# Two cross-attention and feed-forward layers on one core: the mixture-of-experts feed-forward computes the two chosen experts of each token in 92 slot tiles, with rows scattered to and gathered from DRAM, in place of all eight experts

## The chip, the cores and the metric

The kernel runs on one core of a Trainium2 chip. The metric is device time in microseconds (us), the median of the runs shown; lower is better. The engines are TensorE (PE; its weight loads are PEld), VectorE (DVE), ScalarE (ACT), GpSimd (POOL) and SyncE (SP), and 16 DMA engines move data between DRAM and SBUF. A "q" behind an engine's name (SPq) is its sequencer, which issues its DMAs and does its register work.

## The reference

Input `x` is 4 x 1024 tokens of 256 values, the context 4 x 77 rows of 192. Four blocks are added to `x` one after the other: a cross-attention with 16 heads, a quantised feed-forward, a second cross-attention with 16 heads of 64 (attention 2), and a mixture of eight experts. Only the last is computed in another way after the change:

```python
gate_logits = jnp.einsum('bsd,ed->bse', x, Wg) + bg        # x layer-normed, 8 experts
gate_scores = jax.nn.softmax(gate_logits, axis=-1)
topk_scores, topk_idx = jax.lax.top_k(gate_scores, 2)
expert_outputs = jnp.einsum('bsd,eod->bseo', x, W) + b      # W: 8 x 256 x 256
selected = jnp.take_along_axis(expert_outputs, topk_idx[..., None], axis=2)
output = jnp.sum(selected * topk_scores[..., None], axis=2)
...
x = x + ffn(layernorm(x))
```

## The kernel before

The 4096 tokens are 32 tiles of 128 (`NT = 32`), which stay in SBUF as `xs` (128 partitions x 32 x 256, f32). The stages run one after the other over these tiles: attention 1 with the quantised feed-forward behind it (0 to about 600 us of the profile), then the block in `finish`, in which three stages overlap: the down product of the feed-forward (`down`), attention 2 (`att`, function `attention1`) and the mixture of experts (`experts`, function `moe`). Each engine has a program of its own. Every stage gives one generator per engine, which yields after each step, and `finish` writes out by hand how many steps of which stage an engine runs in turn. Between engines there are semaphores.

**Attention 2.** In step t, TensorE transposes the probabilities of tile t (L1316), computes the scores of tile t+2 in four groups of four heads (L1297, three products of high and low parts in fp32r), transposes the normed rows of tile t+3 (L1346) and multiplies the probabilities of tile t with the values (L1367, 30 matmuls of 256 columns). VectorE takes the maxima (L1516), the row sums (L1500), low parts (L1524, L1494, and for the next batch's keys and values L565 and L578) and the statistics of two layer norms (L1561 to L1588). ScalarE makes the exponentials (L1388) and copies out of PSUM (L1380, L1416, L1421). GpSimd divides the probabilities by their sums (L1466), takes powers for the norms (L1459) and adds the result to `xs` (L1477, L1479). SP loads the next batch's keys and values and, once, the expert weights (L1638, L1644 to L1648). In the last steps the expert weights are transposed and split in high and low parts (`MoeWeights`).

**Mixture of experts.** For every token tile TensorE computes all eight experts, two in each matmul of 512 columns: four times six matmuls (L2490), six because x and the weights are split in high and low parts. Beside them stand the gate's logits (L2514), a transpose of the gates (L2526), a transpose of the next rows (L2538) and the bias product (L2551). VectorE picks the two largest logits, makes a mask of gates that is zero for the other six experts, and adds four experts' results times their gates to `xs` (L2638); ScalarE weighs the other four (L2566) and GpSimd adds those up (L2606, L2609). VectorE adds that sum (L2672) and the bias (L2705). The steady part is a hardware loop of two tiles (`pipeline`). SP writes two finished tiles per DMA (L2625).

## Time and profile before

| | |
|---|---|
| three runs | 1108.68, 1114.12, 1115.22 us; median 1114.12 |
| span of the profiled execution, first to last instruction | 1105.0 us |
| busy: PE, DVE, ACT, POOL | 94%, 85%, 63%, 42% of the span |
| mean granted TensorE clock | 0.975 of full speed |
| attention 2 and what overlaps it | about 600 to 889 us |
| mixture of experts alone | 889 to 1105 us |

The profile gives no time of its own for the execution besides its span: 1105.0 us from the first to the last instruction. The median of the runs is 9.1 us above it and the fastest run 3.7 us; this is start and end around the instructions, and the spread of the runs. Durations below come from this one execution. A duration is not the time between two starts: matmuls, and operations of VectorE and ScalarE, overlap their neighbours by up to 0.15 us, so the starts in a row of the timeline say what one more of them costs.

### The profile page before, as it was taken

To read this page: it belongs to the slowest core of one execution; us is meant where nothing else is said; L and a number is where in the kernel's file an instruction comes from. 1 tells how busy PE (TensorE), PEld (TensorE's weight loads), DVE (VectorE), ACT (ScalarE), POOL (GpSimd) and SP (SyncE) were. 2 spreads that over 40 slices of the span, in tenths; PEclk is the share of its full clock that TensorE was granted. 3 is DMA by queue.
4 is the path that set the end of the run, shared out by engine and by line. 5 is a ranking of instruction groups with operands and counts; after the bars stand their busy time and mean duration, and the time that the engine had idled before them with its cause. 6 is when DMAs were issued, how large, how long until landed. Compare 5 with 4: busy or idle time off the path is not lost.

```text
span 1105.0 us, 21065 instructions
## 1 busy us (share of the span) xinstructions
PE 1033.4 (94%) x6538; PEld 878.6 (80%) x6538; DVE 939.7 (85%) x2538; ACT 697.5 (63%) x1848; POOL 467.2 (42%) x527
## 2 busy tenths in 40 slices
PE   7999999998899989787899999999999899999997
PEld 6877878886687756444799999999999878788886
DVE  6899998887776799888667899999988798888885
ACT  2767777674455889678877677777777523333333
POOL 2345454432000588544001366666565543333443
PEclk9999999999899999789899999999999999999999
...
GB/s 286 6 1 2 1 1 1 1 2 7 117 115 152 170 280 239 220 349 347 108 1 53 125 51 48 1 49 49 49 1 1 1 11 19 19 19 19 19 19 29
DMA packets 49783, 82.67 MB, mean 75 GB/s; under 512 B 4359, under 2 KB 35423, under 8 KB 49695
## 3 DMA queue, kind: packets, MB, share of 16 engines
...
## 4 chain that ended last, share of the span: by engine, by line
PE 40%; DVE 7%; issue 2%; ACT 2%; POOL 1%; DMA 1%; DVEq 0%; POOLq 0%; ACTq 0%
PE m_ps L2490 12%; PE a_ps L1297 9%; PE a_ps L1367 9%; PE f_ps L2391 4%; PE a_ps L1316 3%; PE m_ps L2514 1%; DMA k_raw<-vw_scratch 1%; PE a_ps L1346 1%; DVE m_xl L2699 1%; PE m_ps L2538 1%; DVE a_sm L1500 0%; ACT f_oq L2373 0%; DVE a_PTl L1524 0%; DVE a_mx L1516 0%; DVE m_g L2686 0%
## 5 line engine op out<-in xcount | busy, mean ns | idle before, releaser
L1388 ACT ACTIVATE a_U<-a_ps,a_mx 128x80 f32<-128x80 f32 x512 | 125.0, 332 | 23.6 <-DVE a_mx L1516 20.6
L1459 POOL TENSOR_TENSOR a_xrs<-a_xve,mhalf 128x1 f32<-128x1 f32 x32 | 31.5, 985 | 150.0 <-DVE a_xve L1588 150.0
L2606 POOL TENSOR_TENSOR m_half<-m_half 128x512 f32<-128x512 f32 x32 | 41.1, 1283 | 117.1 <-ACT m_half L2566 117.1
L1466 POOL TENSOR_TENSOR a_U<-a_U,a_rc 128x1280 f32<-128x1280 f32 x32 | 74.6, 2333 | 35.5 <-DVE a_rc L1506 35.5
L2573 ACT ACTIVATE m_ex<-m_ls 128x8 f32<-128x8 f32 x32 | 6.7, 209 | 131.1 <-DVE m_ls L2662 131.1
L2490 PE MATMUL m_ps<-m_wh,m_xh 128*128 128x512 f32 x256 | 85.6, 415 | 0.0
L2490 PE MATMUL m_ps<-m_wh,m_xl 128*128 128x512 f32 x256 | 80.0, 393 | 0.0
L2490 PE MATMUL m_ps<-m_wl,m_xh 128*128 128x512 f32 x256 | 79.7, 392 | 0.0
L984 PEld LDWEIGHTS a_ps<-vals,a_PT 128*128 128x128 f32 x640 | 76.4, 192 | 2.0 <-issue 0.4
L1516 DVE TENSOR_REDUCE a_mx<-a_ps 128x4 f32<-128x320 f32 x128 | 60.0, 470 | 19.7 <-PE a_ps L1297 19.6
L1098 DVE TENSOR_SCALAR a_U<-a_ps 128x320 f32<-128x320 f32 x128 | 59.2, 483 | 20.5 <-PE a_ps L891 11.6
L984 PE MATMUL a_ps<-vals,a_PT 128*128 128x34 f32 (+1 forms) x640 | 74.2, 273 | 0.0
L2249 POOL TENSOR_SCALAR f_sg<-f_sg 128x1024 f32<-128x1024 f32 x24 | 30.9, 1287 | 102.0 <-ACT f_sg L2136 101.7
L2638 DVE SCALAR_TENSOR_TENSOR xs<-m_ps,m_g,xs 128x256 f32 (+1 forms) x128 | 61.2, 478 | 11.7 <-PE m_ps L2490 9.1
L1060 POOL TENSOR_TENSOR a_xrs<-a_xve,mhalf 128x1 f32<-128x1 f32 x32 | 21.4, 669 | 109.5 <-DVE a_xve L1174 109.5
L1047 ACT ACTIVATE a_U<-a_U,a_mx 128x80 f32<-128x80 f32 x256 | 67.6, 346 | 0.0
L1297 PE MATMUL a_ps<-k_high,a_xnT 128*128 128x320 f32 x256 | 63.9, 331 | 3.2 <-ACT a_U L1388 3.2
L1380 ACT CAST a_PT<-a_ps 128x512 fp32r<-128x512 f32 (+1 forms) x96 | 46.1, 518 | 31.2 <-PE a_ps L1316 31.1
L1043 ACT ACTIVATE a_U<-a_U 128x640 f32<-128x640 f32 x32 | 23.6, 737 | 65.1 <-POOL a_U L1068 65.1
L1068 POOL TENSOR_TENSOR a_U<-a_U,a_mx 128x320 f32<-128x320 f32 x64 | 45.7, 718 | 30.6 <-DVE a_mx L1103 30.6
L1297 PE MATMUL a_ps<-k_low,a_xnT 128*128 128x320 f32 x256 | 58.4, 309 | 0.0
L1297 PE MATMUL a_ps<-k_high,a_xnl 128*128 128x320 f32 x256 | 58.3, 309 | 0.0
...
## 6 DMA issues: line engine op xcount, KB each, us to landing
up_scratch<-f_ub SPq DMA_DIRECT2D x24, 512.0 KB, 3.0
f_ul<-up_scratch SPq DMA_DIRECT2D x24, 512.0 KB, 5.6
...
h_scratch<-f_hh SPq DMA_DIRECT2D x8, 512.0 KB, 2.7
h_scratch<-f_hl SPq DMA_DIRECT2D x8, 512.0 KB, 3.1
```

What stands on the lines that cost most here:

```text
L984: last = pe.matmul(PV[:, h0 * E0:(h0 + nh) * E0], PTs[t.p][:, j, :], pr.vals[:].rearrange("p b s e -> p (b s e)")[:, bass.ds(t.batch * (NS ...
L1047: last = act.activation(v, v, ACT.Exp, bias=mx[nxt.p][:, h:h + 1])
L1068: pool.tensor_tensor(v, v, mx[a.p][:, 4 * g:4 * g + 4].unsqueeze(2).broadcast_to([P, 4, KP]), ALU.add).then_inc(s_sh, 1)
L1098: dve.tensor_scalar(U[a.p][:, g * QW:(g + 1) * QW], S[sb[g]][:, 0:QW], CLAMP, -CLAMP, ALU.min, ALU.max).then_inc(s_clip, 1)
L1297: last = pe.matmul(bank(a, g)[:, 0:QW], x_[a.p][:, k, :], k_[a.batch % 2][:, k, g * QW:(g + 1) * QW], start=(n == 0), stop=(n == 3 * KT - 1))
L1367: last = pe.matmul(Y[:, 0:D], p_[t.p][:, j, :], v_[:, j, :], start=(n == 0), stop=(n == 3 * NJ - 1))
L1380: act.copy(PTs[t.p][:, js[0]:js[-1] + 1, :].rearrange("p j n -> p (j n)"), R[k][:, 0:len(js) * P]).then_inc(s_PTe, 1)
L1388: last = act.activation(U[a.p][:, h * KP:(h + 1) * KP], bank(a, g)[:, (h % 4) * KP:(h % 4 + 1) * KP], ACT.Exp, bias=mx[a.p][:, h:h + 1])
L1466: pool.tensor_tensor(heads(U[a.p]), heads(U[a.p]), rc[a.p][:].unsqueeze(2).broadcast_to([P, H, KP]), ALU.mult).then_inc(s_N, 1)
L1516: dve.tensor_reduce(mx[a.p][:, 4 * g:4 * g + 4], bank(a, g)[:, 0:QW].rearrange("p (h k) -> p h k", k=KP), AX.X, ALU.max, negate=True).then ...
L2490: last = pe.matmul(o_, x_[a.p][:, k, :], w_[:, k, cols], start=(n == 0), stop=(n == 3 * KT - 1))
L2638: dve.scalar_tensor_tensor(xt(t), X[e // 2][:, (e % 2) * D:(e % 2 + 1) * D], g[t.p][:, e:e + 1], xt(t), ALU.mult, ALU.add).then_inc(s_acc, 1)
```

## The change

The gate is computed during attention 2, by a new class `Routing` (L1700 on). For each token tile, three steps behind attention 2's result, VectorE takes statistics and normed rows (`choices`), TensorE transposes them (`turn`) and multiplies them with the gate's weights in f32 (`logits`), and SP writes the normed rows to DRAM (`store`, L1917) and reads them back (`reload`, L1925). The tiles stand in four groups of 8, 10, 8 and 6 (`GROUPS`). When a group is complete, VectorE finds both experts of all its tokens, their gates, and a slot number for each (token, expert) pair by a chain of 28 small operations (`top_two`, `slots`) with a running count by TensorE between them (`ranks`). A group's slots are sorted by expert, each expert rounded up to tiles of 128, which takes at most 2n + 7 slot tiles for n token tiles: 23, 27, 23 and 19, 92 in all (`SLOTS`). GpSimd scatters every row to its two slots in DRAM by two indirect DMAs per token tile (`send`, L1911).

The stage `moe` (L2773 on) then runs over the 92 slot tiles: SP loads four slot tiles in a DMA, TensorE transposes the tile of slot i+3 (`turn`) and multiplies that of slot i with the one expert whose offset stands in a register (`product`: a bias product and six matmuls of 256 columns), ScalarE and VectorE split x in high and low (`high`, `low`), ScalarE copies the result out (`result`), and SP writes two results per DMA. For every token tile GpSimd gathers its two result rows per token by two indirect DMAs (`fetch`, L2993) into one of six buffers, VectorE adds both times their gates (`combine`), and SP writes the tile out (`leave`). All slot tiles' rows in DRAM, 92 x 128 rows of 1 KB, are first filled with zeros by four DMAs of ScalarE in step 3 of attention 2 (`clear_slots`, L1818). VectorE's row sums in attention 2 are as before.

In `finish` the interleaving of the last steps of attention 2 with the first of the mixture is replaced: every engine runs attention 2 nearly to its end and then one step of `moe`, the rest of attention 2, and the rest of `moe`.

```diff
+GROUPS = (8, 10, 8, 6)
+SLOTS = [2 * n + NE - 1 for n in GROUPS]
+NST = sum(SLOTS)
...
+    def clear_slots(self, act):
+        act.wait_ge(self.s_zero, 1)
+        for g in range(NG):
+            act.dma_start(self.xd[g].rearrange("(i p) d -> p i d", p=P),
+                          self.zero[:].unsqueeze(1).broadcast_to([P, SLOTS[g], D])).then_inc(self.s_zero, 16)
...
+    def send(self, pool, t):
...
+        for i in range(2):
+            pool.indirect_dma_start(
+                out=self.xd[g], out_offset=bass.IndirectOffsetOnAxis(ap=self.slot[:, i, t:t + 1], axis=0),
+                in_=self.xr[t % self.NR][:], in_offset=None).then_inc(self.s_sent[t % self.NR], 16)
...
+    def choices(self, dve, t):
...
+            dve.tensor_tensor(self.lg[:, r - START[GROUP[r]], :], self.logits_at(t), self.mw.bg[:],
+                              ALU.add).then_inc(self.s_L, 1)
...
+            dve.bn_stats(self.stats[:, new % 2, :], self.xt(At(new))).then_inc(self.s_var, 1)
...
+            dve.tensor_scalar(self.xn[r % self.NX][:], self.xt(At(r)), self.ag[:, r % 4, 0:1],
+                              self.rs[:, r % 4:r % 4 + 1], ALU.subtract, ALU.mult).then_inc(self.s_xn, 1)
...
+            dve.bn_aggr(self.ag[:, new % 4, :], self.stats[:, new % 2, :]).then_inc(self.s_var, 1)
+            dve.wait_ge(self.s_var, 3 * new + 2)
+            dve.tensor_scalar(self.ve[:, new % 4:new % 4 + 1], self.ag[:, new % 4, 1:2], EPS, None,
+                              ALU.add).then_inc(self.s_var, 1)
+
+    def link(self, dve, instruction):
+        instruction.then_inc(self.s_chain, 1)
+        self.links += 1
+        dve.wait_ge(self.s_chain, self.links)
...
+            def product(i):
+                g = SLOT_GROUP[i]
+                if i == FIRST_SLOT[g]:
+                    pe.wait_ge(rt.s_slot, 2 * g + 2)
+                    where[g] = nc.values_load_multi_w_load_instructions(
+                        rt.expert[0:1, i:i + SLOTS[g]], engines=[mybir.EngineType.PE], min_val=0,
...
+                e = bass.ds(where[g][i - FIRST_SLOT[g]], D)
...
+                pe.matmul(o_, rt.ones[0:32, :], mw.be[:, e], start=True, stop=False)
+                for x_, w_ in ((xh, mw.wh), (xl, mw.wh), (xh, mw.wl)):
                     for k in range(KT):
+                        last = pe.matmul(o_, x_[i % NH][:, k, :], w_[:, k, e], start=False, stop=(n == 3 * KT - 1))
...
+            for i in range(NST):
+                product(i)
+                if i + AHEAD < NST:
+                    turn(i + AHEAD)
+                rt.logits(pe, STEP0 + i)
+                rt.turn(pe, STEP0 + i)
                 yield
...
+            for t in range(tail + 2, START[3]):
+                rt.send(pool, t)
+            for t in range(START[1]):
+                fetch(t)
+            for t in range(START[3], NT):
+                rt.send(pool, t)
+            for t in range(START[1], NT):
+                fetch(t)
```

The last three lines but one are GpSimd's whole order in the mixture stage; `tail` is 14, so tiles 16 to 25 are sent, 0 to 7 fetched, 26 to 31 sent and 8 to 31 fetched. VectorE combines group 0 from slot 31 on, group 1 from slot 59 on and group 2 from slot 81 on, one tile every second slot (`COMBINE`); the eight tiles that are left follow behind the last slot.

What ScalarE's instructions are in step 3 of attention 2, before: the probabilities' casts (L1380) between the last key cast and the next exponentials.

```order
576 L574 CAST k_high_4796<-k_raw 128x2x320
577 L1380 CAST a_PT_7964<-a_ps 128x512 x2
578 L1380 CAST a_PT_7964<-a_ps 128x256
579 L1388 ACTIVATE a_U_7962<-a_ps,a_mx_7960 128x80 x4
580 L1416 COPY a_yb_7977<-a_ps 128x256
```

And in the changed kernel (L1386 and L1394 are those casts and exponentials, `r_zero` the zero tile, `slot_scratch` the rows in DRAM):

```order
590 L561 CAST k_high_4796<-k_raw 128x2x320
591 L1386 CAST a_PT_8013<-a_ps 128x512 x2
592 L1818 DMA slot_scratch<-r_zero 128x23x256
593 L1818 DMA slot_scratch<-r_zero 128x27x256
594 L1818 DMA slot_scratch<-r_zero 128x23x256
595 L1818 DMA slot_scratch<-r_zero 128x19x256
596 L1386 CAST a_PT_8013<-a_ps 128x256
597 L1394 ACTIVATE a_U_8011<-a_ps,a_mx_8009 128x80 x4
```

Four DMAs of 23, 27, 23 and 19 x 128 rows now stand between the second and the third cast of a tile's probabilities.

VectorE at the end of a step of attention 2 and the start of the next, before:

```order
1295 L1588 TENSOR_SCALAR a_xve<-a_xag 128x1
1296 L565 TENSOR_TENSOR VW_low_4794<-k_raw,VW_high_4793 128x640
1297 L1516 TENSOR_REDUCE a_mx_7960<-a_ps 128x4
1298 L1500 TENSOR_REDUCE a_sm_7967<-a_U_7961 128x16
1299 L1502 SCALAR_TENSOR_TENSOR a_den_7969<-a_U_7961,nneg,a_sm_7967 128x16
1300 L1506 RECIPROCAL a_rc_7971<-a_den_7969 128x16
```

The same place in the changed kernel:

```order
1385 L1597 TENSOR_SCALAR a_xve<-a_xag 128x1
1386 L552 TENSOR_TENSOR VW_low_4794<-k_raw,VW_high_4793 128x640
1387 L1951 TENSOR_TENSOR r_lg<-a_ps,m_bg 128x8
1388 L1956 BN_STATS r_stats<-xs 128x6
1389 L1962 TENSOR_SCALAR r_xn_7955<-xs,r_ag,r_rs 128x256
1390 L1966 BN_AGGR r_ag<-r_stats 128x2
1391 L1968 TENSOR_SCALAR r_ve<-r_ag 128x1
1392 L1526 TENSOR_REDUCE a_mx_8009<-a_ps 128x4
```

Five operations have been put between two steps.

TensorE in the mixture, before, the last half of a token tile:

```order
1989 L2490 MATMUL m_ps<-m_wh,m_xh_7987 128x512 x2
1990 L2490 MATMUL m_ps<-m_wh,m_xl_7989 128x512 x2
1991 L2490 MATMUL m_ps<-m_wl,m_xh_7987 128x512 x2
1992 L2490 MATMUL m_ps<-m_wh,m_xh_7987 128x512 x2
1993 L2490 MATMUL m_ps<-m_wh,m_xl_7989 128x512 x2
1994 L2490 MATMUL m_ps<-m_wl,m_xh_7987 128x512 x2
1995 L2551 MATMUL m_ps<-m_be,m_gT_8015 128x256
```

In the changed kernel, the first slot tile of group 1, with the load of its registers ahead of it:

```order
2184 L2896 TENSOR_LOAD r_expert
2185 L2907 ISA
2186 L2907 MATMUL m_ps<-m_be,r_ones 128x256
2187 L2911 REGISTER_ALU
2188 L2911 MATMUL m_ps<-m_wh,m_xh_8036 128x256
2189 L2911 ISA
2190 L2911 MATMUL m_ps<-m_wh,m_xh_8036 128x256
2191 L2911 MATMUL m_ps<-m_wh,m_xl_8039 128x256 x2
2192 L2911 REGISTER_ALU
2193 L2911 MATMUL m_ps<-m_wl,m_xh_8036 128x256
2194 L2911 REGISTER_ALU
2195 L2911 MATMUL m_ps<-m_wl,m_xh_8036 128x256
```

A slot tile has seven matmuls of 256 columns in place of a token tile's 24 of 512, and register work of the sequencer between them.

## Rows read from the trace of the kernel before

**Rows 1.** Busy time by stage: us, busy per engine, granted clock, DMA share, GB/s.

```profile
700.00:840.00 140.00, 140.00 (x1100) 139.76 (x1099) 128.83 (x330) 109.05 (x369) 88.59 (x85) 1.00 0.10 29
900.00:1050.00 150.00, 146.91 (x716) 118.06 (x715) 132.59 (x563) 49.94 (x178) 59.38 (x72) 1.00 0.06 19
```

**Rows 2.** Chain that ended last, in order of time: start us, us, what.

```profile
943.15 1.49 PE m_ps L2490 x6
...
956.42 1.48 PE m_ps L2490 x6
```

**Rows 3.** Issues on SP's queue: start us, us, what.

```profile
614.91 1.38 SPq L1638 DMA_DIRECT2D m_raw<-in_L_ffn_W  x1
...
616.33 2.29 SPq L1638 DMA_DIRECT2D m_raw<-in_L_ffn_W  x1
...
16.37 3.99 SPq L867 DMA_DIRECT2D xs<-in_x  x1
```

**Rows 4.** Busy time and DMA rate while those DMAs ran, as rows 1.

```profile
616.00:622.00 6.00, 6.00 (x47) 5.99 (x47) 5.09 (x11) 4.15 (x17) 2.33 (x1) 1.00 1.13 337
14.00:18.00 4.00, 3.11 (x21) 2.32 (x22) 3.90 (x28) 1.21 (x4) 0.55 (x1) 1.00 1.09 373
```

**Rows 5.** L546, a DMA of 1280 KB: issue time in ns, min/median/max.

```profile
L546 SPq DMA_DIRECT2D k_raw<-vw_scratch x4: 359/360/367, 591.0 to 784.7; - x4
```

**Rows 6.** VectorE's timeline in attention 2; in brackets idle time before, releaser.

```profile
749.12 0.41 DVE L1569 BATCH_NORM_STATS2 a_stats<-xs 128x6 f32<-128x256 f32 x1
749.62 0.41 DVE L1576 TENSOR_SCALAR a_yb<-a_yb,a_yag,a_yrs 128x256 f32<-128x256 f32 x1
749.95 0.17 DVE L1579 BATCH_NORM_AGGREGATE a_yag<-a_st 128x2 f32<-128x6 f32 x1
...
751.57 0.49 DVE L1516 TENSOR_REDUCE a_mx<-a_ps 128x4 f32<-128x320 f32 x1 [0.46 <-PE a_ps L1297]
...
759.96 0.49 DVE L1516 TENSOR_REDUCE a_mx<-a_ps 128x4 f32<-128x320 f32 x1 [0.42 <-PE a_ps L1297]
```

**Rows 7.** TensorE's timeline: transposes, products with the values, f32 products.

```profile
763.95 1.35 PE L1367 MATMUL a_ps<-VW_low,a_PT 128*128 128x256 f32 x10
765.13 1.35 PE L1367 MATMUL a_ps<-VW_high,a_PTl 128*128 128x256 f32 x10
766.32 1.03 PE L1316 MATMUL a_ps<-ident,a_U 128*128 128x128 f32 x8
...
62.35 1.06 PE L957 MATMUL a_ps<-a_xnT,wq 128*128 128x128 f32 x8
...
887.87 1.36 PE L1367 MATMUL a_ps<-VW_high,a_PTl 128*128 128x256 f32 x10
```

**Rows 8.** VectorE's timeline in the mixture stage, small dependent operations.

```profile
954.25 0.23 DVE L2686 SCALAR_TENSOR_TENSOR m_g<-m_ex,m_rs,m_sel 128x8 f32<-128x8 f32 x1
954.51 0.17 DVE L2689 CAST m_gp<-m_g 128x16 fp32r<-128x16 f32 x1
954.72 0.17 DVE L2692 TENSOR_TENSOR m_gp<-m_g,m_gp 128x8 fp32r<-128x8 f32 x1
```

**Rows 9.** Operations on the tile `m_ps`: duration ns min/median/max.

```profile
L2566 ACT ACTIVATE m_half<-m_ps,m_g x128: 460/474/493, 892.1 to 1099.1; 128x256 f32<-128x256 f32 x128
L2588 ACT CAST m_xh<-m_ps x32: 352/372/374, 871.8 to 1086.8; 128x256 fp32r<-128x256 f32 x32
L2699 DVE TENSOR_TENSOR m_xl<-m_ps,m_xh x32: 414/424/425, 872.2 to 1087.2; 128x256 fp32r<-128x256 f32 x32
```

**Rows 10.** Register work of TensorE's sequencer, ns.

```profile
L88 PEldq FUSED_REGOPS x16: 50/50/50, 299.2 to 1059.8; - x16
L88 PEldq ALU_OP x16: 32/32/32, 317.6 to 1072.7; - x16
```

**Rows 11.** DMA issues of the page: KB each, us from issue to landing.

```profile
h_scratch<-f_hh SPq DMA_DIRECT2D x8, 512.0 KB, 2.7
...
out<-xs SPq DMA_DIRECT2D x16, 256.0 KB, 2.1
...
m_raw<-in_L_ffn_W SPq DMA_DIRECT2D x2, 1024.0 KB, 9.5
```

**Rows 12.** GpSimd's probabilities and TensorE's use of them; GpSimd beside VectorE.

```profile
745.63 2.33 POOL L1466 TENSOR_TENSOR a_U<-a_U,a_rc 128x1280 f32<-128x1280 f32 x1 [0.51 <-DVE a_rc L1506]
...
749.54 1.04 PE L1316 MATMUL a_ps<-ident,a_U 128*128 128x128 f32 x8
...
955.79 1.28 POOL L2606 TENSOR_TENSOR m_half<-m_half 128x512 f32<-128x512 f32 x1 [4.13 <-ACT m_half L2566]
...
956.22 1.00 DVE L2716 TENSOR_SCALAR m_xn<-xs,m_ag,m_rstd 128x256 f32 x1
```

**Rows 13.** The end: the last operations of the timeline.

```profile
1098.54 0.28 PE L2551 MATMUL m_ps<-m_be,m_gT 96*128 96x256 f32 x1
...
1102.44 0.38 SPq L2625 DMA_DIRECT2D out<-xs  x1
```

More of the change, by code:

```diff
@@ L36 @@
 NE = 8
+GROUPS = (8, 10, 8, 6)
+NG = len(GROUPS)
+START = [sum(GROUPS[:g]) for g in range(NG)]
+GROUP = [g for g in range(NG) for _ in range(GROUPS[g])]
+SLOTS = [2 * n + NE - 1 for n in GROUPS]
+FIRST_SLOT = [sum(SLOTS[:g]) for g in range(NG)]
+NST = sum(SLOTS)
+NBACK = 6
 def tile_heads(j):
@@ L165, in _program @@
     s_vw, s_go = stack.enter_context(nc.semaphore("vw")), stack.enter_context(nc.semaphore("gout"))
+    s_sent = [stack.enter_context(nc.semaphore(f"sent{i}")) for i in range(Routing.NR)]
+    s_back = [stack.enter_context(nc.semaphore(f"back{i}")) for i in range(NBACK)]
     nneg = sbuf(stack, "nneg", [P, B])
@@ L1257, in attention1 @@
         behind, spare = R[2][:, D:2 * D], X[:, D:2 * D]
-        rest = [(2 * NWT + i, S[i // 2][:, i % 2 * D:(i % 2 + 1) * D]) for i in range(2 * NE + 1 - 2 * NWT)]
+        rest = [(2 * NWT + i, S[i // 2][:, i % 2 * D:(i % 2 + 1) * D]) for i in range(2 * NE - 2 * NWT)]
         def filled(n):
-            return min(n - n % 2 + 2, 2 * NE + 1)
+            return n - n % 2 + 2
         def heads(u):
@@ L1397, in body @@
                         act.wait_ge(s_y, t.of(lambda n: n - 1))
-                    for k in range(3):
-                        probs(t, k)
+                    probs(t, 0)
+                    probs(t, 1)
+                rt.copies(act, t.t0)
+                if t.ok():
+                    probs(t, 2)
                 if beside(t) is not None:
@@ new lines, in moe, with at @@
+        T, Y = [ps[b][:, 0:D] for b in (3, 1, 5)], [ps[b][:, 0:D] for b in (0, 4, 6)]
+        def at(name, shape, offset, dt=F32):
+            return nc.alloc_sbuf_tensor_at(name, shape, dt, offset=offset)
+        row = D * 4
+        xin = [at(f"m_xin{i}", [P, LC, D], mw.raw_at + i * LC * row) for i in range(NXIN)]
+        ys_at = [mw.raw_at + NXIN * LC * row, mw.raw_at + (NXIN * LC + 2) * row, mw.base + NE * 2 * row]
+        ys = [at(f"m_ys{i}", [P, 2, D], ys_at[i]) for i in range(NY)]
+        x_at = mw.rows_at + NE * row
@@ new lines, in scalar, with high, result @@
+        def scalar(act):
+            def high(i):
+                if i >= NST:
+                    return
+                act.wait_ge(s_T, i + 1)
+                if i >= NH:
+                    act.wait_ge(s_E, i - NH + 1)
+                act.copy(xh[i % NH][:].rearrange("p k n -> p (k n)"), T[i % len(T)]).then_inc(s_xh, 1)
+            def result(i):
+                u, j = UNIT_OF[i]
+                act.wait_ge(s_E, i + 1)
+                if j == 0 and u >= NY:
+                    act.wait_ge(s_stored[u % NY], 16 * (u // NY))
+                act.copy(ys[u % NY][:, j, :], Y[i % len(Y)]).then_inc(s_y, 1)
+            high(0)
+            high(1)
+            yield
+            for i in range(NST):
+                high(i + 2)
+                result(i)
+                rt.copies(act, STEP0 + i)
+                yield
@@ new lines, in gpsimd, with fetch @@
+        def gpsimd(pool):
+            def fetch(t):
+                g = GROUP[t]
+                if t == START[g]:
+                    last = UNIT_OF[FIRST_SLOT[g] + SLOTS[g] - 1][0]
+                    for b in range(NY):
+                        pool.wait_ge(s_stored[b], 16 * ((last - b) // NY + 1))
+                if t >= NBACK:
+                    pool.wait_ge(s_done, 2 * (t - NBACK + 1))
+                for i in range(2):
+                    pool.indirect_dma_start(
+                        out=back[t % NBACK][:, i, :], out_offset=None, in_=yd[g],
+                        in_offset=bass.IndirectOffsetOnAxis(ap=rt.slot[:, i, t:t + 1], axis=0)
+                    ).then_inc(s_back[t % NBACK], 16)
+            for t in range(STEP0, STEP0 + 3):
+                rt.moves(pool, t)
+            for t in range(tail + 2, START[3]):
[6 more added lines that the diff above has]
+                fetch(t)
+            yield
```

842 lines of the change are left out of this document (489 added, 353 removed).

## The prediction

> **What bounds the kernel now.** I read the busy time by stage first, then the chain, then the timelines of both stages. In attention 2 TensorE is busy in all of the 140 us shown, with VectorE at 92% [rows 1]; a step takes 8.39 us, and VectorE idles 0.42 to 0.46 us of it, waiting for scores [rows 6]. In the mixture stage TensorE is busy 98% [rows 1] and two token tiles take 956.42 - 943.15 = 13.3 us in the chain [rows 2], 6.6 us each. So both stages belong to TensorE, and in the first VectorE is only half a microsecond from being the bound. The change takes work from TensorE in the second stage and puts work on VectorE in the first. The sum is made against the span, 1105.0 us; the median is 9.1 us more.
>
> **Term 1, the zero fill, on ScalarE in step 3.** It is 92 x 128 rows of 1 KB, 11,776 rows, 12.06 MB. Does issuing it hold ScalarE? On SP's queue a DMA of 1 MB issued into idle queues took 1.38 us, the next one 2.29, and one issued behind several others 3.99 [rows 3], while DMAs ran at 337 to 373 GB/s with all 16 engines busy [rows 4]: 1.05 MB at such a rate is 2.8 to 3.1 us, so the issue of a large DMA goes at about the rate at which data leave, once some amount is outstanding. The DMAs of L1638 land 9.5 us after issue [rows 11], the second at about 625.8; its issue returned at 618.6. At 337 GB/s some 2.2 MB was then outstanding (an estimate). Then ScalarE is held for (12.06 - 2.2) MB / 345 GB/s = 28.6 us. ScalarE feeds every step, and the other engines have at most a step's slack, of which I give 1.6. **Plus 27 us.** Bounds: 0, if a queue takes all of it as it takes 1280 KB in 0.36 us [rows 5]; 34, if nothing may be outstanding and the last of it is counted.
>
> **Term 2, the routing work in each step of attention 2.** VectorE gets a logits addition, statistics, a normalisation, an aggregate and a tiny scalar operation. By starts in the row, statistics and aggregate cost 0.33 to 0.5 and 0.1 each [rows 6]; with waits between dependent ones I take 0.15 + 0.35 + 0.35 + 0.2 + 0.2 = 1.25 us. The 0.45 of waiting goes first: +0.8 a step, VectorE at 9.2 us. TensorE gets two transposes (eight take 1.03 us, one more costs about 0.11) and two f32 products; in f32 four matmuls of 128 columns are eight records in 1.06 us, 0.12 each [rows 7], so two products cost 0.45. That is 8.39 + 0.67 = 9.06, below VectorE: the bound changes hands. 25 steps of 0.8 and 2 us for the first ones is **plus 22 us**. Bounds: 17 (0.67 x 25, VectorE hidden) and 32 (1.25 x 25). GpSimd gets a power and, in 13 steps, two indirect DMAs; its probabilities are ready at 747.96 and TensorE starts on them at 749.54 [rows 12], so these are hidden up to 1.3 us a DMA.
>
> **Term 3, the chains for the choices.** 28 operations per group, each waiting for the last. Such ones start 0.21 to 0.26 us apart with 8 to 16 elements [rows 8]; here most have 64 to 216, so 0.28 on average, 8 us a group. Groups 0 and 1 fall into steps in which VectorE is the bound: **plus 16 us** (12 to 20).
>
> **Term 4, what goes.** The last products of attention 2 end at 889.1 [rows 7]. From there to the end are 215.9 us, and the first tile's products and logits stand in attention 2's last steps, 3 more: **minus 219 us**.
>
> **Term 5, 92 slot tiles.** TensorE: ten matmuls of 256 columns start within 1.18 us [rows 7], so seven are 0.83, and two transposes 0.22: 1.05 us. Register work, four ALU operations and two fused ones, is 0.23 [rows 10] if none of it is hidden. ScalarE makes two copies of 0.37 us and VectorE one low part of 0.42 [rows 9], both less than 1.05. DMA: per slot tile 131 KB in and 131 KB out, and, over the stage, 64 gathers' and some 38 scatters' worth of the same, 32 output tiles and some reloads, in all about 40 MB; at 345 GB/s 117 us, 1.27 per slot. TensorE with registers 1.28, DMA 1.27: I take 1.3 and 120 us. Bounds 1.1 (101 us) and 1.5 (138 us). In slots 0 to 8 the last tiles' routing and the chains of groups 2 and 3 are on VectorE, and TensorE waits for its low parts: 9 steps with 1.1 to 2.2 us too much, 12 us. Start 3 us. The four loads of 19 to 27 registers are in no row; a lower bound is one fused operation, 0.05 us, an upper one the 2.1 us of a small DMA's landing [rows 11] twice. I take 2 us each, 8 in all.
>
> The Trainium skill (Runtime: NRT & Kernel Launch, "Instruction fetch mechanics") puts a register load at about 200 ns per register; by it the four would be an estimated 18 us, 10 more than my term. No row here shows one.
>
> **Term 6, the tail.** Behind the last slot: result copy 0.4, store 0.4 to issue and 2.5 to land [rows 11], then twelve gathers by GpSimd, the last landing in 2.5, two additions 0.9, output 0.4 and 2.1. What an indirect DMA costs GpSimd is in no row. Below it is a plain issue, 0.38 us [rows 13]; above, nothing in the trace bounds it but GpSimd's own operations, up to 2.3 us. I take 1.2, near L2606 [rows 12]: 14.4 us. Tail 24 us, of which the present one (from 1098.8 [rows 13] to 1105.0) is already in term 4. Terms 5 and 6: 3 + 120 + 12 + 8 + 24 = **plus 167 us.**
>
> **Sum:** 27 + 22 + 16 - 219 + 167 = +13 us, span 1118 us, time 1118 + 9 = **1127 us**, 1.2% slower. The dense experts are worth less than they look, because 24 matmuls of 512 columns become 20 of 256 with their overhead, and 52 us gained there are spent ahead of it.
>
> **Rivals.**
> The faster side: **the fill does not hold ScalarE**. It decides by how deep a queue of ScalarE is; 0.36 us for 1280 KB speaks for it, the 3.99 us against. Then 1100 us; with a slot at 1.1 us 1082. It is faster by over 1% from a hold of 2 us down or, with a longer one, if slots are quicker.
> **GpSimd's indirect DMAs set the pace.** In the first 24 slots SP reloads a row tile every second slot and waits for a send four back; above 1.3 us a DMA, slots go at GpSimd's pace, as SP's loads and stores queue behind that wait. At 2.0 us: +17 there, +10 in the tail, +12 where VectorE's combines wait for gathers, which holds the low parts: 1166 us. Nothing speaks against it but that no row shows it.
> **GpSimd and VectorE get in each other's way.** VectorE's L2716 takes 0.41 us normally and 1.00 beside a GpSimd operation that ends with it [rows 12]. If each indirect DMA holds such an operation by 0.6 us twice a step in the 13 steps with sends, and more in combines, that is +15: 1142 us. DMA at 297 GB/s with these 1 KB rows would give much the same, 1145. On the former the Trainium skill (SBUF — State Buffer, "Who interferes with whom") says that a VectorE operation in a two-port mode and GpSimd's descriptor writing exclude each other through a shared port; the 1.00 us agrees as far as one operation beside another goes.
> **The change doesn't do what it says**: the number of slot tiles is fixed and every one is computed, so this rival is out.
>
> **How the numbers follow.** A measurement of this kernel tells about 1% from no change, 1103 to 1125. Forecast case (1112 to 1140) 0.38; no hold (1082 to 1110) 0.30; GpSimd's pace 0.12; port or DMA rate 0.20. Faster: 0.24 of the second and 0.03 of the first, 0.27. Same: 0.06 and 0.17, 0.23. Slower: the rest, 0.50. The range cuts a tenth at either side: 1084 to 1164. Cases of one sign alone don't hold most of it, but slower has half; the forecast's own range is 1112 to 1140.
>
> **What would show it.** Term 1: the four issues at L1818 together over 20 us on ScalarE's queue and a hole of that length in TensorE's row about 645 us; if they take 1 us, it is wrong. Term 2: VectorE's idle time before L1526 gone, steps of 9.2 us. Term 3: chains of about 8 us. Term 5: starts of the bias products (L2907) 1.3 us apart. Term 6: 24 us from the last product to the end, twelve gathers 1.2 us apart. The forecast is wrong if the hold is absent, if slots take 1.1 or 1.5, or if an indirect DMA costs GpSimd far from 1.2 us.

## The result and the profile after

| | before | after |
|---|---|---|
| median of the runs | 1113.71 us (4 runs, 1108.68 to 1115.22) | 1174.57 us (4 runs, 1168.06 to 1178.47) |
| ratio, with its 95% interval | | 1.0528 [1.0473, 1.0582] |
| span of the profiled execution | 1105.0 us | 1176.4 us |
| mean granted TensorE clock | 0.975 | 0.911 |

The changed kernel is 5.3% slower; 1.2% was forecast, and the time lies outside the range. The spans differ by 71.4 us, the medians by 60.9. The difference of 10 is in stages that the change doesn't touch: the same operation of the FFN stage (L2351, now L2698) starts at 560.82 us in the one profile and at 570.88 in the other. So times of after are compared below from there on: 10.1 us are taken off, and 61.3 remain, of which the sum forecast 13. The other 48 are the subject.

The stages, in the views of [rows 1]: attention 2, slots 0 to 9, a stretch behind the second register load, a steady stretch of slots, the tail.

```profile
730.00:760.00 30.00, 29.30 (x231) 29.00 (x231) 29.16 (x83) 22.21 (x75) 19.57 (x21) 1.00 0.06 19
...
965.00:1010.00 45.00, 39.24 (x157) 31.48 (x157) 24.13 (x95) 10.56 (x35) 24.75 (x29) 0.55 0.52 166
...
1030.00:1045.00 15.00, 9.58 (x36) 7.69 (x36) 1.27 (x3) 2.24 (x6) 11.44 (x12) 0.54 0.71 232
1052.00:1075.00 23.00, 23.00 (x147) 18.30 (x146) 13.79 (x32) 10.37 (x32) 11.93 (x12) 1.00 0.90 287
...
1152.00:1176.40 24.40, 1.30 (x8) 0.95 (x7) 8.05 (x17) 0.74 (x2) 11.40 (x12) 0.61 0.44 135
```

In attention 2 TensorE and VectorE are now both busy 97 to 98%. In the slot stage the granted clock is the thing to see: 0.55 and 0.54 in two of the stretches, near the lower of its two levels (1.2 GHz; 1.00 is 2.4 GHz), where [rows 1] showed 1.00.

The fill on ScalarE's queue, and TensorE's row at that place:

```profile
651.57 0.39 ACTq L1818 DMA_DIRECT2D slot_scratch<-r_zero  x1
651.67 0.59 ACT L1386 CAST a_PT<-a_ps 128x512 fp32r<-128x512 f32 x1
651.99 23.71 ACTq L1818 DMA_DIRECT2D slot_scratch<-r_zero  x3
675.75 0.37 ACT L1386 CAST a_PT<-a_ps 128x256 fp32r<-128x256 f32 x1 [23.49 <-issue]
```
```profile
677.06 0.90 PE L1298 MATMUL a_ps<-k_high,a_xnT 128*128 128x320 f32 x2 [22.44 <-ACT a_U L1394]
```

The first of four issues takes 0.39 us, the other three 23.7 together; TensorE stands for 22.4, and the step, by starts of L1526, takes 33.7 us where 8.4 is usual.

TensorE's timeline in a steady slot, which answers to [rows 7]: seven products and two transposes, and the next bias product 1.43 us behind the first.

```profile
1022.56 0.38 PE L2907 MATMUL m_ps<-m_be,r_ones 32*128 x1
1022.87 0.51 PE L2911 MATMUL m_ps<-m_wh,m_xh 128*128 x2
1023.21 0.40 PE L2911 MATMUL m_ps<-m_wh,m_xl 128*128 x2
1023.45 0.41 PE L2911 MATMUL m_ps<-m_wl,m_xh 128*128 x2
1023.70 0.38 PE L2888 MATMUL m_ps<-ident,m_xin 128*128 128x128 f32 x2
1024.00 0.38 PE L2907 MATMUL m_ps<-m_be,r_ones 32*128 x1
```

The three pairs of products start 0.24 apart, as the sum had it; but 0.30 pass from the transposes to the bias product, 0.31 from there to the first product, and 0.34 to the second pair.

The second register load, 27 registers on the sequencer's queue (ns), and the slots behind it:

```profile
L2896 PEldq TENSOR_LOAD <-r_expert x1: 9154/9154/9154, 1026.0 to 1026.0; - x1
```
```profile
1028.00 0.38 PE L2888 MATMUL m_ps<-ident,m_xin 128*128 128x128 f32 x2
1035.42 0.57 PE L2907 MATMUL m_ps<-m_be,r_ones 32*128 x1 [7.04 <-issue]
...
1037.93 0.58 PE L2907 MATMUL m_ps<-m_be,r_ones 32*128 x1
```

The load begins at 1026.0, TensorE works on what is queued until 1028.4 and then stands 7.0 us. The next slot takes 2.51 us where 1.43 is usual. The four loads took 2.55, 9.15, 5.96 and 5.48 us, and 4, 3 and 5 slots of about 2.5 us follow the last three.

GpSimd's indirect DMAs (costliest groups of the page), and the last bias product:

```profile
L1911 POOL DMA_INDIRECT slot_scratch<-r_xr,r_slot x64 | 63.8, 996 | 52.6 <-issue 51.4
L2993 POOL DMA_INDIRECT m_back<-back_scratch,r_slot x64 | 61.0, 954 | 47.1 <-DMA back_scratch<-m_ys 21.5
```
```profile
1152.02 0.38 PE L2907 MATMUL m_ps<-m_be,r_ones 32*128 x1
```

### The profile page after: what moved, and what is told of

Its sections match the earlier page's. It is cut to its first block and busy times, and to the rows that moved or that the text cites. A ratio compares the mean times of both kernels' runs of the same rounds, so it can differ in the third digit from the quotient of the medians.

```text
span 1176.4 us, 20848 instructions
## 1 busy us (share of the span) xinstructions
PE 1041.2 (89%) x6570; PEld 883.8 (75%) x6570; DVE 889.3 (76%) x2165; ACT 696.3 (59%) x1816; POOL 535.4 (46%) x592
## 5 line engine op out<-in xcount | busy, mean ns | idle before, releaser
L1394 ACT ACTIVATE a_U<-a_ps,a_mx 128x80 f32<-128x80 f32 x512 | 125.4, 333 | 51.1 <-DVE a_mx L1526 49.9
L2957 DVE TENSOR_TENSOR m_xl<-m_ps,m_xh 128x256 fp32r<-128x256 f32 x92 | 39.0, 425 | 92.2 <-ACT m_xh L2933 91.4
L2940 ACT COPY m_ys<-m_ps 128x256 f32<-128x256 f32 x92 | 34.3, 373 | 122.9 <-PE m_ps L2911 122.9
L1298 PE MATMUL a_ps<-k_high,a_xnT 128*128 128x320 f32 x256 | 67.6, 346 | 26.9 <-ACT a_U L1394 24.6
L1386 ACT CAST a_PT<-a_ps 128x512 fp32r<-128x512 f32 (+1 forms) x96 | 46.4, 518 | 71.1 <-PE a_ps L1317 45.7
L1911 POOL DMA_INDIRECT slot_scratch<-r_xr,r_slot x64 | 63.8, 996 | 52.6 <-issue 51.4
L2993 POOL DMA_INDIRECT m_back<-back_scratch,r_slot x64 | 61.0, 954 | 47.1 <-DMA back_scratch<-m_ys 21.5
L971 PEld LDWEIGHTS a_ps<-vals,a_PT 128*128 128x128 f32 x640 | 79.5, 198 | 2.2 <-issue 0.4
L1085 DVE TENSOR_SCALAR a_U<-a_ps 128x320 f32<-128x320 f32 x128 | 59.3, 484 | 24.5 <-PE a_ps L878 15.6
L971 PE MATMUL a_ps<-vals,a_PT 128*128 128x34 f32 (+1 forms) x640 | 77.2, 279 | 0.0
L2596 POOL TENSOR_SCALAR f_sg<-f_sg 128x1024 f32<-128x1024 f32 x24 | 31.1, 1296 | 101.2 <-ACT f_sg L2483 100.9
L1526 DVE TENSOR_REDUCE a_mx<-a_ps 128x4 f32<-128x320 f32 x128 | 60.1, 471 | 18.4 <-PE a_ps L1298 17.9
L1534 DVE TENSOR_TENSOR a_PTl<-a_ps,a_PT 128x512 fp32r<-128x512 f32 (+1 forms) x96 | 53.9, 590 | 19.4 <-ACT a_PT L1386 19.3
L1298 PEld LDWEIGHTS a_ps<-k_high,a_xnT 128*128 128x128 f32 x256 | 40.5, 194 | 28.9 <-ACT a_U L1394 25.4
```

Of the source, the lines that this page charges most:

```text
L971: last = pe.matmul(PV[:, h0 * E0:(h0 + nh) * E0], PTs[t.p][:, j, :], pr.vals[:].rearrange("p b s e -> p (b s e)")[:, bass.ds(t.batch * (NS ...
L1085: dve.tensor_scalar(U[a.p][:, g * QW:(g + 1) * QW], S[sb[g]][:, 0:QW], CLAMP, -CLAMP, ALU.min, ALU.max).then_inc(s_clip, 1)
L1298: last = pe.matmul(bank(a, g)[:, 0:QW], x_[a.p][:, k, :], k_[a.batch % 2][:, k, g * QW:(g + 1) * QW], start=(n == 0), stop=(n == 3 * KT - 1))
L1386: act.copy(PTs[t.p][:, js[0]:js[-1] + 1, :].rearrange("p j n -> p (j n)"), R[k][:, 0:len(js) * P]).then_inc(s_PTe, 1)
L1394: last = act.activation(U[a.p][:, h * KP:(h + 1) * KP], bank(a, g)[:, (h % 4) * KP:(h % 4 + 1) * KP], ACT.Exp, bias=mx[a.p][:, h:h + 1])
L1526: dve.tensor_reduce(mx[a.p][:, 4 * g:4 * g + 4], bank(a, g)[:, 0:QW].rearrange("p (h k) -> p h k", k=KP), AX.X, ALU.max, negate=True).then ...
```

## The experiments

All are edits of the changed kernel. Medians in us; the ratio is to the kernel before, run on the same chip. The edits were not all run on one chip, so the ratios compare them better than the medians do: by ratios the changed kernel loses 28 us in e6 (30 by medians), 15 in e2 (19), 17 in e5 (20), 12 in e8 (11) and 51 in e9 (53). Gains below are by medians where nothing else is said. Steps of attention 2 are counted from start to start of L1526, slots from start to start of the bias product.

| run | median | ratio [95%] |
|---|---|---|
| the changed kernel | 1174.6 | 1.0528 [1.0473, 1.0582] |
| e1 fill on SyncE | 1165.7 | 1.0515 [1.045, 1.058] |
| e2 loads of four | 1156.0 | 1.0394 [1.0351, 1.0437] |
| e3 constant experts | 1153.4 | 1.037 [1.0318, 1.0423] |
| e4 VectorE more | 1173.9 | 1.0565 [1.0508, 1.0622] |
| e5 fill in pieces | 1155.1 | 1.0376 [1.0311, 1.0441] |
| e6 bias of 128 rows | 1144.2 | 1.0278 [1.0199, 1.0357] |
| e7 no bias product | 1138.6 | 1.0242 [1.017, 1.0313] |
| e8 TensorE kept busy | 1163.4 | 1.0422 [1.035, 1.0495] |
| e9 three together | 1121.8 | 1.0072 [1.0043, 1.0101] |
| e10 four together | 1113.2 | 0.9999 [0.9968, 1.0031] |
| e11 pieces on ScalarE | 1153.2 | one run |
| e12 constant experts, 128 rows | 1112.5 | 0.9991 [0.9961, 1.002] |
| e13 reloads spread | 1111.1 | 0.9969 [0.994, 0.9998] |
| e14 loads of one | 1111.4 | 0.9966 [0.9939, 0.9992] |
| e15 stores by ScalarE | 1109.2 | 0.9946 [0.9911, 0.9981] |

**e1, the fill on SyncE's queue.**

```diff
+            rt.clear_slots(sp)
             sp.wait_ge(s_kl, 4)
             fold.load_values(sp, 1)
...
-        if t == 3:
-            self.clear_slots(act)
```

> The zero fill is issued by SyncE in the 50 us in which its queue has nothing to do, instead of by ScalarE in step 3; the same bytes go to the same rows. If what cost time is that the issuing engine is held while ScalarE's work waits, the 23.5 us of TensorE's hole go, and with them the half clock behind it: 24 to 28 us less than the changed kernel (1174.6), about 1148 us. Rival: the fill costs by its DMA traffic, whoever issues it; then 0 to 5 us less, and SyncE's later loads come late instead.

The ratio is that of the changed kernel within its interval. SyncE's queue, and what waited (us in total, times, longest):

```profile
643.03 24.57 SPq L1819 DMA_DIRECT2D slot_scratch<-r_zero  x4
667.65 7.88 SPq L533 DMA_DIRECT2D k_raw<-vw_scratch  x1
```
```profile
ACT VW_high L549 <- DMA k_raw<-vw_scratch: 20.8, 1, 20.8
```

SyncE is held 24.6 us by the same DMAs, and the batch's value weights, issued behind them, come 20.8 us late, so that TensorE stands 20.5 us after all, one step later. The theory's first half holds (the issuing engine is held), its forecast fell: a load issued behind 12 MB on the same queue is late. The rival had the size (0 to 5 us; by ratios 1.5) and the late loads; that the traffic itself takes the time is refuted by e5, which moves the same bytes without a hole.

**e5, the fill in pieces, and e11, the same from ScalarE.**

```diff
+    PIECES = [(g, k, min(8, SLOTS[g] - k)) for g in range(NG) for k in range(0, SLOTS[g], 8)]
...
             for t in range(LAST - 7):
                 rt.store(sp, t)
+                rt.clear_piece(sp, t)
```

> The zero fill goes out in 13 pieces of up to 1 MB, one per token tile, from SyncE's queue in attention 2, none from ScalarE. In e1 SyncE took the whole fill, and the load of a batch's value weights queued behind it came 20.8 us late, so the hole of TensorE only moved. Theory: with at most 1 MB ahead of any load neither ScalarE nor a load is late, and the hole and the half clock behind it go: 24 to 30 us less than the changed kernel (1174.6), about 1147 us. Rival: 12 MB of writes cost the steps something wherever they are; then each piece makes its step 1 us or more longer and 12 us or less are gained.

> The 13 pieces of the fill are issued by ScalarE, one per step from step 3 on, in place of four large DMAs. Theory: the issue holds its engine only beyond some 2.2 MB outstanding; then each takes 0.4 to 0.5 us of ScalarE, no hole in TensorE's row, time as in e5 (1155 us) or a little more. Rival: each MB holds ScalarE for the 2.9 us that its data take; then steps 2 to 3 us longer in 13 steps, 1180 us.

Issue times in ns, first e5, then e11:

```profile
L1823 SPq DMA_DIRECT2D slot_scratch<-r_zero x13: 359/434/692, 679.1 to 807.1; - x13
```
```profile
L1822 ACTq DMA_DIRECT2D slot_scratch<-r_zero x13: 366/366/384, 650.1 to 768.8; - x13
```

The same 12 MB cost ScalarE 0.37 us per piece, and both kernels lose the hole: the step there takes 8.64 us in e5 where it took 33.7. The gain is 19.5 us by medians, 5 less than the least that was forecast. Three steps grew from 10.1, 8.9 and 12.4 to 11.9, 11.8 and 15.2 us; a batch's keys, issued behind a piece, come late there:

```profile
ACT k_high L561 <- DMA k_raw<-key_scratch: 3.3, 1, 3.3
```

**e4, more work on VectorE.**

```diff
+            dve.bn_stats(self.again[:, new % 2, :], self.xt(At(new)))
             dve.bn_stats(self.stats[:, new % 2, :], self.xt(At(new))).then_inc(self.s_var, 1)
```

> VectorE makes the statistics of each token tile twice in attention 2, some 0.35 us more per step, in 32 steps; the second result is not used. Theory: VectorE is the bound of these steps (9.1 us each); then 9 to 12 us more than the changed kernel, 1185 us, and steps of 9.4 us. Rival: TensorE bounds them and VectorE has slack left; then 0 to 3 us more.

No difference in time that can be measured. By starts of L1526 a step of 9.08 us grew to between 9.22 and 9.29, and from 8.83 to 9.15 in the two early steps in which TensorE has no logits to make. First the changed kernel, then e4:

```profile
740.74 0.49 DVE L1526 TENSOR_REDUCE a_mx<-a_ps 128x4 f32<-128x320 f32 x1
749.81 0.49 DVE L1526 TENSOR_REDUCE a_mx<-a_ps 128x4 f32<-128x320 f32 x1
```
```profile
752.61 0.49 DVE L1526 TENSOR_REDUCE a_mx<-a_ps 128x4 f32<-128x320 f32 x1
761.90 0.49 DVE L1526 TENSOR_REDUCE a_mx<-a_ps 128x4 f32<-128x320 f32 x1
```

Some 0.35 us more work made these steps 0.2 us longer. So in most steps VectorE had some 0.15 to 0.2 us left, and TensorE, at 9.08, was the bound; both theories were half right, and the rival nearer.

**e3, constant experts.**

```diff
-                    where[g] = nc.values_load_multi_w_load_instructions(...)[1]
-                e = bass.ds(where[g][i - FIRST_SLOT[g]], D)
+                e = slice(i % NE * D, (i % NE + 1) * D)
```

> Leaves out the choice of expert per slot: slot i uses expert i mod 8 by a constant offset, so the products are not those of the reference; there are no register loads and no register arithmetic on TensorE, all else is as in the changed kernel. Theory: the slot of 1.44 us is TensorE's own issue with register work in it; then slots start 1.1 to 1.15 us apart, no holes and no half clock from slot 10 on, about 55 us less than the changed kernel, 1120 us. Rival: DMA, busy 78% in this stretch, becomes the bound at once; then slots of 1.3 us and 35 to 40 us less, 1137 us.

Both numbers of mine fell. TensorE's timeline:

```profile
1015.92 0.38 PE L2903 MATMUL m_ps<-m_be,r_ones 32*128 32x256 f32 x1
1016.23 0.50 PE L2907 MATMUL m_ps<-m_wh,m_xh 128*128 128x256 f32 x2
...
1017.05 0.38 PE L2888 MATMUL m_ps<-ident,m_xin 128*128 128x128 f32 x2
1017.36 0.38 PE L2903 MATMUL m_ps<-m_be,r_ones 32*128 32x256 f32 x1
```

Without a register in it the slot takes 1.44 us as before, to the hundredth. So register arithmetic was hidden. That the gaps sit at the same places in every slot speaks against DMA as well; e6 settles it. What the 21 us show is the price of the loads with what follows them, less a stall at slot 31, which takes 3.3 us more than its neighbours here and has three slots of 2.5 us behind it.

**e6, a bias product of 128 rows, and e7, none.**

```diff
-        self.be = nc.alloc_sbuf_tensor_at("m_be", [32, EW], F32R, offset=self.rows_at)
+        self.be = nc.alloc_sbuf_tensor_at("m_be", [P, EW], F32R, offset=self.rows_at)
...
-                pe.matmul(o_, rt.ones[0:32, :], mw.be[:, e], start=True, stop=False)
+                pe.matmul(o_, rt.ones[:, :], mw.be[:, e], start=True, stop=False)
```

> The bias product of each slot contracts over 128 rows (2 of bias, 126 of zeros) instead of 32. In e3, without registers, a slot still took 1.43 us: TensorE stands 0.17 us ahead of the bias product and 0.31 us pass from its start to the next product. Theory: that is the change between a product of 32 rows and one of 128; then a slot takes 1.15 to 1.2 us and the kernel some 20 us less than the changed one, 1154 us. Rival: it is the price of a product behind a wait, or of a change of operand, whatever the rows; then 1.44 us as before and no difference.

> Leaves out the bias product of every slot, so the output lacks the experts' biases; registers and loads stay. Theory of e6: the slot loses the product (0.12) and both changes of rows (0.25), 1.07 us, some 28 us less, 1147 us, with DMA then likely the bound at 1.15. Rival: the slot loses only the product, 1.32 us and 10 us less.

TensorE's timeline of e6, and busy time and DMA of a stretch of it:

```profile
1003.07 0.37 PE L2907 MATMUL m_ps<-m_be,r_ones 128*128 x1
1003.27 0.40 PE L2911 MATMUL m_ps<-m_wh,m_xh 128*128 x2
1003.51 0.40 PE L2911 MATMUL m_ps<-m_wh,m_xl 128*128 x2
1003.75 0.41 PE L2911 MATMUL m_ps<-m_wl,m_xh 128*128 x2
1004.00 0.38 PE L2888 MATMUL m_ps<-ident,m_xin 128*128 128x128 f32 x2
1004.13 0.37 PE L2907 MATMUL m_ps<-m_be,r_ones 128*128 x1
```
```profile
1025.00:1055.00 30.00, 26.99 (x224) 26.07 (x224) 16.98 (x40) 15.35 (x50) 22.68 (x25) 1.00 0.97 325
```

Same products, four times the rows, and the slot falls from 1.43 to 1.06 us: 0.30 + 0.31 became 0.13 + 0.20, and the next pair follows after 0.24 where 0.34 passed. At half clock a slot falls from 2.51 to 1.93. This is the largest single cause that an edit has shown, 30 us (28 by ratios), although the intervals with register loads grew here, from 18.7 us for the last three together to 26.0. Without the product at all a slot takes 0.93 to 0.94 us (e7):

```profile
1000.10 0.38 PE L2888 MATMUL m_ps<-ident,m_xin 128*128 128x128 f32 x2
...
1001.03 0.38 PE L2888 MATMUL m_ps<-ident,m_xin 128*128 128x128 f32 x2
```

So the product itself costs the 0.12 that the sum gave it, and the changes of rows 0.38. What TensorE does at such a change these runs don't show. The Trainium skill (TensorE: Matmul & The Clock Gate, "Why this matters for your kernels") says of a single product of 32 rows that it takes the time of one of 128; the recorded durations agree, 0.38 and 0.37 us. The cost is not in the product but at its two borders. The starts and e6 show it, the recorded duration doesn't. With short slots DMA is busy 97%, and stalls of 1 to 3 us appear in single slots.

**e2, loads of four, and e14, loads of one (the latter on e13).**

```diff
+                j = i - FIRST_SLOT[g]
+                if j % 4 == 0:
                     where[g] = nc.values_load_multi_w_load_instructions(
-                        rt.expert[0:1, i:i + SLOTS[g]], engines=[mybir.EngineType.PE], min_val=0,
+                        rt.expert[0:1, i:i + min(4, SLOTS[g] - j)], engines=[mybir.EngineType.PE], min_val=0,
```

> The expert numbers of a group are loaded four at a time, ahead of every fourth slot, instead of 19 to 27 at once. Theory: a load takes longer the more registers it fills (2.6 to 9.2 us now), and TensorE's queue holds some 2.4 us of work, so that loads of four hide behind it; then the three holes of 3.4 to 7.0 us and the half clock behind each go, about 30 us less than the changed kernel, 1145 us. Rival: a load costs a fixed 2.5 us or more whatever its size; then there are 25 of them, each with a hole of up to 1 us or more, and the time stays or grows by up to 40 us.

> As e13, with one register loaded per slot in place of four every fourth slot. Loads of four took 0.34 us at first and 1.0 to 1.5 us later, under DMA traffic, and every fourth slot of e9 and e10 is 0.5 to 1.6 us longer. Theory: the time goes by registers, and 0.3 us per slot hides behind queued work where 1.3 us does not; then 5 to 9 us less than e13 (e12, without loads, was 9 us below e9). Rival: a load has a fixed part, so 92 of them cost more than 25; then 5 us or more above e13.

Load times in ns, e2 and e14:

```profile
L2898 PEldq TENSOR_LOAD <-r_expert x24: 338/1126/2496, 966.2 to 1124.9; - x24
```
```profile
L2906 PEldq TENSOR_LOAD <-r_expert x92: 296/320/1074, 935.6 to 1077.9; - x92
```

In e2 the three holes and the half clock behind them are gone, but that is worth 18.6 us (15 by ratios) and not 30. A stall at slot 31 comes up here too (5.15 us, two slots at half clock behind it), where SyncE's queue takes 5.9 us over two stores, and six of the slots 61 to 69 take 2.3 to 2.9 us. Ahead of 1000 us a load of four takes 0.34 us (the first 0.53), later mostly 1.0 to 1.5, when DMA is busier. Half of the loads of one take at most 0.32 us, the longest 1.07. So for most of the stage a register costs about 0.3 us whether it comes alone or with three others, while in the quiet first loads four took hardly longer than one. In e14 the peaks of every fourth slot are gone, but most slots take 1.2 to 1.5 us in place of 1.05: the same sequencer time, spread. Neither theory of e14 holds; nothing is gained.

**e8, TensorE kept busy.**

```diff
+        if t >= NT and 0 <= r < NT:
+            for _ in range(8):
+                pe.transpose(self.S[2][:, 0:P], self.c["ident"][:], self.c["ident"][:])
         if 0 <= r < NT:
             pe.wait_ge(self.s_Te, r + 1)
```

> Eight transposes of the identity, results unused, stand ahead of the wait for each of the last seven tiles' router products (two steps of attention 2 and slots 0 to 4), 0.9 us of work each at full clock. Theory: slots 0 to 9 took 37 us because TensorE ran at half its clock after the short idle stretches there; kept busy it stays at full clock, those slots take 1.5 to 3 us each, and 10 us less are needed in all, 1165 us. Rival: the routing's own chain of work sets these slots; then 3 to 6 us more.

11 us less by medians (the two intervals overlap a little). Slot 0 starts at 971.3 us, where it started at 971.5. The granted clock falls at 977 us instead of 970 and returns at 991 instead of 1011. The same stretch of the changed kernel and of e8:

```profile
991.00:994.00 3.00, 2.73 (x11) 1.96 (x9) 0.34 (x1) 0.66 (x3) 2.10 (x3) 0.50 0.29 89
```
```profile
991.00:994.00 3.00, 3.00 (x26) 2.71 (x25) 0.53 (x2) 0.92 (x3) 2.39 (x3) 1.00 0.45 151
```

Slots 5 and 6 take 1.44 us where they took 2.5; slots 1 to 3, at 4.6 to 7.3 us, are longer than before (4.4 to 6.4), since they run at half clock with more work. Slots 0 to 9 together take 30.9 us; they took 37.4 in the changed kernel and 33.7 in e1, e5 and e11, whose slot stage is the same program. Keeping TensorE at work pays here though it adds work; the surer sign of it is e10 against e9.

**e9, e10 and e12, edits together.** e9 is e6, e2 and the pieces behind each step's loads; e10 adds e8; e12 is e9 with constant experts.

> Three edits at once: bias product of 128 rows, loads of four registers, the fill in pieces from SyncE, now behind that step's loads instead of ahead of them (in e5 two batches' keys came 3.3 and 4.5 us late behind a piece). If their gains (30, 18, 19 us) touch different waits they add: about 1105 us, and slots of 1.05 us. Rival: in e6 DMA was busy 97% of the stretch with the short slots, so the slot stage cannot go below what its bytes take; then 1115 to 1125 us, with SyncE's issues of several us each and waits for the stores of results.

> As e9, with the eight dummy transposes of e8 as well. If TensorE sets the first nine slots, 8 to 11 us less than e9, about 1097 us; if DMA sets the slot stage as a whole, under 4 us less than e9.

> As e9, but the expert of each slot is a constant, as in e3 (products not the reference's), so there is no register load at all. It tells what loads of four still cost: if they hide entirely, the time of e9 within 3 us; if each shows a part, 5 to 12 us less than e9.

The gains of 30, 18.5 and 19.5 us sum to 68; e9 has 53 (60 and 51 by ratios). The slots between stalls are 1.05 us, and the stalls grew: this is e9's rival, partly. e10 gains 8.6 more, with intervals apart, and slots 0 to 9 fall from 31.1 to 25.9 us, so TensorE does set the first slots. e12 is 9.3 below e9, with intervals apart: loads of four are not hidden. In e10 slot 31 takes 7.2 us. SyncE's queue there, and ScalarE:

```profile
989.92 6.13 SPq L1931 DMA_DIRECT2D r_xr<-row_scratch  x4
...
998.25 4.65 SPq L2847 DMA_DIRECT2D back_scratch<-m_ys  x2
```
```profile
1001.59 0.37 ACT L2948 COPY m_ys<-m_ps 128x256 f32<-128x256 f32 x1 [7.79 <-DMA back_scratch<-m_ys]
```

**e13 and e15, two of SyncE's waits.**

```diff
-    AGAIN[24] = AGAIN.get(24, ()) + tuple(range(START[3], START[3] + 4))
-    AGAIN[50] = tuple(range(START[3] + 4, NT))
+    for j in range(4):
+        AGAIN[30 + 2 * j] = (START[3] + j,)
+    for j in range(NT - START[3] - 4):
+        AGAIN[50 + 2 * j] = (START[3] + 4 + j,)
```
```diff
                 act.copy(ys[u % NY][:, j, :], Y[i % len(Y)]).then_inc(s_y, 1)
+                if UNIT_END[u] == i + 1:
+                    act.wait_ge(s_y, UNIT_END[u])
+                    act.dma_start(yd[g][...], ys[u % NY][:, 0:size, :]).then_inc(s_stored[u % NY], 16)
```

> As e10, but the reloads of the last group's row tiles stand one in every second slot from slot 30 on, where four of them stood together in slot 24. In e10 SyncE's queue took 6.1 us over these four (the first wait for sends of GpSimd), the results' stores behind it came late, ScalarE waited 7.8 us for a buffer and slot 31 took 7.2 us, followed by three slots at half clock. Theory: that is the wait; then 7 to 10 us less than e10 (1113), 1105 us. Rival: DMA is full there anyway; then the stall comes a few slots later and 0 to 3 us are gained.

> As e13, with the stores of the slots' results issued by ScalarE behind its copy instead of by SyncE. Theory: SyncE's waits no longer reach the results; ScalarE pays 0.4 us per two slots, which it has; 3 to 8 us less than e13. Rival: ScalarE is now held when DMA is full, and with it its conversions; then as e13 or 5 us more.

In e13 the stall at slot 31 and the half clock behind it are gone, but others came (2.4 us at slot 33, 5.0 at 61), and 2 us are gained by medians where 7 to 10 were expected: the rival; the intervals of e10 and e13 overlap, so even these 2 us are not certain. e15 takes 2 us off that, unclear by itself. Against the kernel before it is 0.9946 [0.9911, 0.9981]; the intervals of e13 and e14 also end just below 1. So the best of these versions is about half a percent faster than the kernel before. The slot stage of e15, all but the ends:

```profile
960.00:1075.00 115.00, 94.43 (x747) 88.44 (x747) 57.36 (x148) 56.04 (x168) 79.11 (x83) 1.00 0.94 311
```

DMA is busy 94% of it at full clock. How much of the remainder is the bytes and how much register loads and waits can't be told from these runs; a version that moves fewer bytes was not tried.

## Why the prediction was wrong, by its own steps

**Term 1, the fill: right.** 27 us forecast; ScalarE was held 23.5 and the step was 25 us longer, by the mechanism named (a large DMA's issue goes at the rate of the data, 345 GB/s while it lasts); e11 shows the other side of it, 0.37 us per MB when little is outstanding. The 2.2 MB that may be outstanding (7.2 us at 337 GB/s, its own working, are 2.4) were too few: the first DMA, 3.0 MB, took 0.39 us to issue. The rival of no hold fell.

**Term 2, the steps of attention 2: size right, reason wrong.** TensorE's 9.06 us was measured as 9.08. VectorE, given 9.2, needs some 8.9 (e4): "the bound changes hands" did not happen in the steady steps. Off by 0.1 us a step, 3 us in all.

**Term 3, the chains: 3 us too small, within its bounds.** The operations start 0.25 us apart, less than the 0.28 assumed:

```profile
820.79 0.22 DVE L2019 TENSOR_TENSOR r_cmp<-a_ps,r_kx 128x64 f32<-128x64 f32 x1
821.04 0.22 DVE L2022 TENSOR_REDUCE r_te<-r_cmp 128x8 f32<-128x64 f32 x1
821.29 0.23 DVE L2023 TENSOR_TENSOR r_lx<-r_te,r_lt 128x64 f32<-128x64 f32 x1
```

But the eight steps with chains took 95.4 us, and the same steps of the kernel before, in some of which VectorE also splits the expert weights, 71.2. Of the 24.2 more, 5.4 are term 2's 0.67 a step; 19 are left, where 28 operations 0.25 apart, twice, would be 14 and 16 was forecast. The conversion of a batch's keys (L565, 0.82 us on VectorE) falls into some of these steps; that it accounts for the rest is read from the timeline, not tested.

What the sum had nothing for is five other steps of 10.1 to 11.5 us, 8 us above 9.08 together. In the two longest ScalarE waits for a batch's value weights, 2.50 and 2.15 us, which it never did before:

```profile
767.49 0.73 ACT L549 CAST VW_high<-k_raw 128x640 fp32r<-128x640 f32 x1 [2.50 <-DMA k_raw<-vw_scratch]
```

Why they come late was not tested. Together terms 1 to 3 end attention 2 at 955.0 us (965.1 less 10.1) where 951 follows from them: 4 us.

**Term 4** is arithmetic from before and stands.

**Term 5, the slots, is the step that failed.** 3 + 120 + 12 + 8 = 143 us were forecast; from the last values product (963.9) to the last bias product (1152.0) it is 188, 45 more. The parts, each beside the words that it answers:
- "TensorE with registers 1.28": the 1.05 in it was exact (e6), the 0.23 of register work is hidden (e3), and 0.38 for the change between 32 and 128 rows was missing. 65 slots at 1.44 instead of 1.3 are 9 us. In a slot at half clock the same change costs 0.58; that is inside the parts below.
- "I take 2 us each" for the register loads: they took 2.6 to 9.2, and TensorE stood 2.4, 7.0, 3.8 and 3.4 us, 17 in all, 9 more than forecast. The range of 0.05 to 4.2 us had no row behind it that fitted. The Trainium skill (Runtime: NRT & Kernel Launch, "Instruction fetch mechanics") puts a load at about 200 ns per register, an estimated 18 us for the four. In the trace they take 23.1 us for 92 registers, 0.25 each on average, but 0.11 in the first load and 0.34 in the longest.
- What came behind the loads was not in the sum at all: 12 slots at about half the clock, 29 us where 15.6 were counted, 14 more. [rows 1] showed a granted clock of 1.00 wherever the prediction looked, and TensorE hardly stood there. e2, which takes the holes away, takes these slots away with them; it has slots at half clock behind other stalls, two behind that at slot 31 and three from slot 67 on.
- "TensorE waits for its low parts" in slots 0 to 8, 12 us: slots 0 to 9 took 37.4 us, 12 more than the 25 counted. TensorE does not wait for low parts there in the trace; half clock (e8) and the 32 rows (e6) are part of the cause, and the transposes and products of the last tiles' logits, which stand in slots 0 to 4, are read as the rest, not tested.

These parts are 44 of the 45 us. Some of them is this one execution: from the first to the last bias product it took 180.5 us, and e1, e4, e5 and e11, whose slot stage is the same program, 167.7 to 174.7. Against e1 nearly all of the difference is in how many slots run at half clock. So the miss of term 5 is 32 to 45 us.

The upper bound of 1.5 us per slot held the time of a steady slot, but no bound covered the holes and the clock together, which is why the range missed.

**Term 6, the tail: right.** 24.4 us measured from 1152.0, 24 forecast; an indirect DMA takes GpSimd 0.95 us there and they start 1.25 apart, 1.2 forecast.

**The rivals.** GpSimd's pace did not decide in the changed kernel, but its mechanism, SyncE's reload behind a send with the results' stores behind it, appears as soon as the slots come sooner: at slot 31 of e2 and e3, which have no register holes, and of e10. VectorE beside GpSimd: no such loss shows in the steady steps. DMA at 0.90 busy in the steady stretch was not the bound, since e6 moves the same bytes in less time; whether it is in e6, at 0.97, no run shows.
